# Attention and routed FFN on 8 cores: v computed with q and k of its block, a new order of each slot, and loads in order of need

### Which function is being tuned?

```python
x = x + attention(layernorm(x))   # x: 16 x 2048 x 1024, f32; H = 8, K = 64
x = x + ffn(layernorm(x))

# attention: q, k, v reshaped to (B, H, C, .), so a head is 256 whole rows
q = (x @ Mq).reshape(B, H, C, K); k = (x @ Mk).reshape(B, H, C, K)
v = (x @ Mv).reshape(B, H, C, 128)
w = softmax(q k^T / 8, axis=2)    # over the queries i, for each key j
out = (w v).reshape(B, C, 1024)

# ffn: dense product, and a low-rank term of one of 4 experts (rank 1, 2, 4, 8)
base = x @ W.T
lw = softmax(l2norm(x @ Wp.T + bp) @ l2norm(sim) * exp(min(temp, CLAMP_MAX)))
ret = where(arange(4) == argmax(lw), lw, 0)
return base + sum_e ret[e] * (x @ Wd[e].T) @ Wu[e].T
```

### Which lines change?

- v of block t+1 is computed in slot t, with q and k (of blocks 0 and 1 in slot 0). VectorE copies it unscaled from PSUM to a bf16 buffer (vr), and in slot t+2 scales the copy into vs.
- The slot has a new order on all engines: statistics and keys first, then queries and v, with the output product spread from the second pair on and ended before the FFN. The ring of exponential tiles has 36 instead of 40.
- Slot 0 and the two last slots have orders of their own. In the last one, the products with W for block 15 go to PSUM banks that are free by then, ahead of its gates, and y of it is stored in four pieces.
- The transposes of block 0 come before the loads of the router's preparation, wv is asked for once they have landed, and the other weights once those of block 1 have. The transposes of block t+2 are issued in slot t (before: of block t+1).

```diff
+NE = 36
 PN = 286
...
-TURNS = ("V0", "V1", "V2", "ST", "V3", "P0", "P1", "K0", "K1", "Q0", "Q1", "R1",
-         "G", "R2", "F0", "F1", "F2", "F3")
+TURNS = ("ST", "K0", "K1", "Q0", "Q1", "U0", "U1", "U2", "U3", "V0", "V1", "P0", "P1",
+         "V2", "V3", "R1", "R2", "G", "F0", "F1", "F2", "F3")
+END = ((NBLK, "ST"), (NBLK, "P0"), (NBLK, "P1"), (NBLK, "G"), (NBLK, "F0"),
+       (NBLK, "F1"), (NBLK + 1, "ST"), (NBLK, "F2"), (NBLK, "F3"), (NBLK + 1, "P0"),
+       (NBLK + 1, "P1"), (NBLK + 1, "G"))
...
+            def store_last():
+                b = NBLK - 1
+                for u in range(4):
+                    e.wait_ge(d_y, 5 if u == 3 else u + 1)
+                    c0 = (b % 8) * 2048 + u * 512
+                    e.dma_start(dr[f"y{b // 8}"].ap()[:, c0:c0 + 512],
+                                x2[b % 2][:, u * 512:(u + 1) * 512]
+                                ).then_inc(y_out[b % 2], 16)
...
             load_tokens(0)
...
-            for t in range(-1, NBLK + 2):
-                load_tokens(t + 2)
+            transpose_h1(0)
+            load_tokens(1)
+            swap_k(-1)
+            transpose_h1(1)
+            load_tokens(2)
+            load_prep()
+            swap_k(0)
+            transpose_h1(2)
+            load_tokens(3)
+            for t in range(1, NBLK + 2):
                 load_residual(t - 1)
-                transpose_h1(t + 1)
                 swap_k(t)
-                store(t)
+                transpose_h1(t + 2)
+                load_tokens(t + 3)
+                if t <= NBLK:
+                    store(t)
+            store_last()
...
             e.dma_start(wk[:], dr["wk"].ap()).then_inc(W["wk"], 16)
             e.dma_start(wq[:], dr["wq"].ap()).then_inc(W["wq"], 16)
+            e.wait_ge(h_tr[0], 32)
             e.dma_start(wv[:], dr["wv"].ap()).then_inc(W["wv"], 16)
+            e.wait_ge(h_tr[1], 32)
             e.dma_start(wpd[:, :, 0:271],
...
-            def values(t, u):
-                b = t - 1
+            def values(t, u, b=None, name="V"):
+                b = t + 1 if b is None else b
...
                     if i < 16 and i % 4 == 0:
-                        read_out(e, t, f"V{i // 4}")
+                        e.wait_ge(d_vs, 4 * b + i // 4 + 1)
...
-            e.wait_ge(d_c, 4)
-            for t in range(-1, NBLK + 2):
+            def last_main(ot):
+                for d in range(DT):
+                    w0 = d * 1024 + ot * 128
+                    e.matmul(last_bank(ot)[:, 0:256], wwt[:, w0:w0 + 128],
+                             h2[:, d * 256:(d + 1) * 256], start=(d == 0), stop=False)
+            def last_up(ot):
+                e.matmul(last_bank(ot)[:, 0:256], wup[:, ot * 128:(ot + 1) * 128], gT[:],
+                         start=False, stop=True).then_inc(p_y, 1)
+            def slot(t):
                 scores(t, 0)
+                statistics(t)
+                keys(t, 0)
+                scores(t, 1)
+                output(t, 0, 2)
+                keys(t, 1)
+                scores(t, 2)
+                output(t, 2, 2)
+                queries(t, 0)
+                scores(t, 3)
+                output(t, 4, 2)
+                queries(t, 1)
+                scores(t, 4)
+                output(t, 6, 2)
                 values(t, 0)
-                scores(t, 1)
+                scores(t, 5)
+                output(t, 8, 2)
                 values(t, 1)
-                scores(t, 2)
-                values(t, 2)
-                statistics(t)
-                scores(t, 3)
-                values(t, 3)
-                output(t, 0, 2)
-                scores(t, 4)
-                output(t, 2, 5)
-                scores(t, 5)
-                output(t, 7, 5)
                 scores(t, 6)
-                output(t, 12, 2)
+                output(t, 10, 3)
                 project(t, 0)
                 scores(t, 7)
-                output(t, 14, 2)
+                output(t, 13, 3)
                 project(t, 1)
                 scores(t, 8)
-                keys(t, 0)
+                values(t, 2)
                 output(t, 16, 2)
                 scores(t, 9)
-                keys(t, 1)
+                values(t, 3)
                 output(t, 18, 2)
                 scores(t, 10)
-                queries(t, 0)
-                output(t, 20, 2)
+                output(t, 20, 5)
                 scores(t, 11)
-                queries(t, 1)
-                output(t, 22, 2)
+                gates(t)
+                output(t, 25, 5)
                 scores(t, 12)
-                if t == 0:
-                    prep_norm()
-                gates(t)
-                output(t, 24, 2)
+                output(t, 30, 2)
                 ffn(t, 0)
                 scores(t, 13)
-                if t == 0:
-                    prep_logits()
-                output(t, 26, 2)
                 ffn(t, 1)
                 scores(t, 14)
-                output(t, 28, 2)
                 ffn(t, 2)
                 scores(t, 15)
-                output(t, 30, 2)
                 ffn(t, 3)
+            e.wait_ge(d_c, 4)
+            keys(-1, 0)
+            keys(-1, 1)
+            queries(-1, 0)
+            queries(-1, 1)
+            scores(0, 0)
+            scores(0, 1)
+            scores(0, 2)
+            keys(0, 0)
+            scores(0, 3)
+            keys(0, 1)
+            scores(0, 4)
+            queries(0, 0)
+            scores(0, 5)
+            queries(0, 1)
+            scores(0, 6)
+            values(0, 0, 0, "U")
+            scores(0, 7)
+            values(0, 1, 0, "U")
+            scores(0, 8)
+            values(0, 2, 0, "U")
+            scores(0, 9)
+            values(0, 3, 0, "U")
+            scores(0, 10)
+            values(0, 0)
+            scores(0, 11)
+            values(0, 1)
+            scores(0, 12)
+            values(0, 2)
+            scores(0, 13)
+            values(0, 3)
+            scores(0, 14)
+            prep_norm()
+            scores(0, 15)
+            prep_logits()
+            for t in range(1, NBLK):
+                slot(t)
+            t = NBLK
+            statistics(t)
+            output(t, 0, 16)
+            project(t, 0)
+            project(t, 1)
+            output(t, 16, 16)
+            gates(t)
+            ffn(t, 0)
+            ffn(t, 1)
+            statistics(t + 1)
+            ffn(t, 2)
+            ffn(t, 3)
+            project(t + 1, 0)
+            project(t + 1, 1)
+            e.wait_ge(a_e, 32 * NBLK)
+            e.wait_ge(d_xo, 4 * NBLK)
+            for ot in range(5):
+                last_main(ot)
+            gates(t + 1)
+            last_main(5)
+            read_out(e, t + 1, "P1")
+            last_main(6)
+            read_out(e, t + 1, "G")
+            for ot in range(7):
+                last_up(ot)
+            last_main(7)
+            last_up(7)
...
-            def values(t, u):
+            def values(t, u, b=None, name="V"):
+                b = t + 1 if b is None else b
+                if not is_block(b):
+                    return
+                tt, s = u // 2, u % 2
+                if u == 0 and b >= 2:
+                    e.wait_ge(d_vs, 4 * (b - 1))
+                e.wait_ge(p_v, 4 * b + u + 1)
+                e.tensor_copy(vr[b % 2][:, tt, s * 512:(s + 1) * 512],
+                              bank(t, f"{name}{u}")[:]).then_inc(done(t, f"{name}{u}"), 1)
+            def scale_values(t, u):
                 b = t - 1
                 if not is_block(b):
                     return
@@ -663,13 +790,17 @@
                     e.wait_ge(d_sr, b + 1)
                     if b:
                         e.wait_ge(p_o, 32 * b)
-                e.wait_ge(p_v, 4 * b + u + 1)
+                if b == 0:
+                    read_out(e, 0, f"U{u}")
+                else:
+                    read_out(e, b - 1, f"V{u}")
                 j0 = tt * 8 + s * 4
+                c = slice(s * 512, (s + 1) * 512)
                 e.tensor_tensor(
-                    vs[tt][:, s * 512:(s + 1) * 512].rearrange("p (a b) -> p a b", b=128),
-                    bank(t, f"V{u}")[:].rearrange("p (a b) -> p a b", b=128),
+                    vs[tt][:, c].rearrange("p (a b) -> p a b", b=128),
+                    vr[b % 2][:, tt, c].rearrange("p (a b) -> p a b", b=128),
                     srec[:, j0:j0 + 4].unsqueeze(2).broadcast_to([128, 4, 128]),
-                    op=ALU.mult).then_inc(done(t, f"V{u}"), 1)
+                    op=ALU.mult).then_inc(d_vs, 1)
...
+            def add_last(first, count, src):
+                xv = x2[(NBLK - 1) % 2][:, first * 256:(first + count) * 256]
+                e.wait_ge(p_y, first + count)
+                e.tensor_tensor(xv.rearrange("p (a b) -> p a b", b=256),
+                                xv.rearrange("p (a b) -> p a b", b=256),
+                                src.rearrange("p (a b) -> p a b", b=512)[:, :, 0:256],
+                                op=ALU.add).then_inc(d_y, 1)
+            def slot(t):
```

(221 more changed lines are left out.)

### Where does the old version spend its time?

How to read it: one execution, slowest core, us unless ns; L and a number is a source line. 1 busy time by engine, 2 the same in 40 slices (tenths; PEclk the granted TensorE clock), 3 DMA queues, 4 the chain that set the end, 5 groups by cost and what they waited for, 6 DMA issues and landing times.

```text
span 953.4 us, 16572 instructions; the slowest of 8 cores (950.0 to 953.4 us)
## 1 busy us (share of the span) xinstructions
PE 819.2 (86%) x5165; PEld 440.8 (46%) x5256; DVE 380.7 (40%) x655; ACT 606.2 (64%) x1284; POOL 136.5 (14%) x108
## 2 busy tenths in 40 slices
PE   0036798999999999999999999999999999998956
PEld 0022534454545555454545454555545454544544
DVE  2102112444454453635344445445363534243632
ACT  0008678777777677767677777767776767677100
POOL 2000001212121212111021212121211102021320
PEclk9996789999999999999999999999999999999987
DMA  9963030304050412214050505041221403020211
GB/s 181 175 113 78 12 111 18 105 13 155 12 156 12 133 35 92 64 48 119 13 155 12 155 13 156 12 133 34 93 64 50 118 12 111 13 89 2 89 45 44
DMA packets 48562, 72.51 MB, mean 76 GB/s; under 512 B 36192, under 2 KB 37472, under 8 KB 43744
## 3 DMA queue, kind: packets, MB, share of 16 engines
q1 hardware_dynamic: 46432, 64.28, 23.1%
q0 software_dynamic: 2048, 7.17, 4.8%
HBM read 49.26 MB, written 16.78 MB: 69 GB/s over the span
## 4 chain that ended last, share of the span: by engine, by line
PE 70%; DVE 10%; issue 7%; ACT 6%; SPq 3%; DMA 3%; POOL 0%; DVEq 0%; ACTq 0%; POOLq 0%
PE ps_m L432 12%; PE ps_m L551 12%; PE ps_x L417 11%; PE ps_o L454 10%; PE ps_o L452 9%; PE ps_m L520 6%; ACT s_E L913 4%; SPq L321 3%; DMA s_h1T<-s_h1tok 2%; DVE s_lm L777 2%; PE ps_m L504 2%; PE ps_m L486 2%; DVE s_bnst L710 2%; DVE s_x L751 2%; DVE s_win L783 2%
## 5 line engine op out<-in xcount | busy, mean ns | idle before, releaser
L913 ACT ACTIVATE s_E<-ps_x 128x1024 bf16<-128x1024 f32 x512 | 521.0, 1023 | 208.5 <-PE ps_x L419 206.4
L454 PE MATMUL ps_o<-s_E,s_vs 128*128 128x512 bf16 x512 | 194.0, 379 | 6.4 <-issue 4.7
L452 PE MATMUL ps_o<-s_E,s_vs 128*128 128x512 bf16 x450 | 171.4, 381 | 0.5 <-DVE s_x L751 0.5
L551 PE MATMUL ps_m<-s_h,s_wwt 128*128 128x256 bf16 x1024 | 131.0, 275 | 7.7 <-ACT s_qn L971 7.7
L432 PE MATMUL ps_m<-s_wv,s_h1T 128*128 128x512 bf16 x483 | 118.6, 384 | 3.3 <-issue 2.2
L504 PE MATMUL ps_m<-s_h1T,s_wk 128*128 128x256 bf16 x512 | 65.4, 284 | 63.2 <-DMA s_h1T<-s_h1tok 63.2
L551 PEld LDWEIGHTS ps_m<-s_h,s_wwt 128*128 128x128 bf16 x1024 | 100.0, 99 | 36.1 <-issue 13.8
L417 PE MATMUL ps_x<-s_qn,s_ks 64*128 64x512 bf16 x256 | 98.7, 386 | 16.1 <-ACT s_E L913 14.6
L417 PE MATMUL ps_x<-s_qn,s_kn 64*128 64x512 bf16 x256 | 101.1, 395 | 7.4 <-ACT s_E L913 6.4
L913 ACT ACTIVATION_READ_ACCUMULATOR s_E<-ps_x 128x1 f32 x512 | 102.6, 200 | 0.0
L419 PE MATMUL ps_x<-s_qn,s_ks 64*128 64x512 bf16 x256 | 101.3, 396 | 0.0
(11 more groups left out here) (96 smaller groups left out, 780.1 us busy)
## 6 DMA issues: line engine op xcount, KB each, us to landing
s_xtok<-xn SPq DMA_DIRECT2D x32, 512.0 KB, 6.2
s_x<-xt SPq DMA_DIRECT2D x16, 1024.0 KB, 6.6
y<-s_x SPq DMA_DIRECT2D x16, 1024.0 KB, 4.6
s_ks<-s_kn SPq DMA_DIRECT2D x32, 128.0 KB, 2.4
s_wv<-wv POOLq DMA_DIRECT2D x1, 2048.0 KB, 35.4
s_wwt<-wwt POOLq DMA_DIRECT2D x1, 2048.0 KB, 55.1
s_wk<-wk POOLq DMA_DIRECT2D x1, 1024.0 KB, 17.6
s_x<-wpn SPq DMA_DIRECT2D x1, 1024.0 KB, 17.3
```

The lines of the kernel that those rows point to most:

```text
L452: e.matmul(ps_o[:, 0:512], w, et[:, 0:512], start=(i % 16 == 0), stop=(i % 16 == 15))
L454: e.matmul(ps_o[:, 512:1024], w, et[:, 512:1024], start=(i % 16 == 0), stop=(i % 16 == 15)).then_inc(p_o, 1)
L551: e.matmul(out[:, o * 256:(o + 1) * 256], wwt[:, w0:w0 + 128], h2[:, d * 256:(d + 1) * 256], start=(d == 0), stop=False)
L913: e.activation(etile(g), ps_x[g % 2][:], AF.Exp, bias=0.0, scale=SCALE, accum_out=spart[b % 2][:, i:i + 1]).then_inc(a_e, 1)
```

### What were the times without the change?

| what | us |
|---|---|
| median of 3 runs (954.03 to 954.56) | 954.37 |
| profiled execution, slowest core | 954.89 |
| its span (the cores: 950.0 to 953.4) | 953.4 |
| TensorE matmul busy | 819.2 (86%) |
| ScalarE busy | 606.2 (64%) |
| VectorE busy | 380.7 (40%) |
| GpSimd busy | 136.5 (14%) |
| v of a quarter block, 8 matmuls, in the chain of waits | 1.83 |
| from one exponential to the next in slot 0, while nothing else holds it | 1.00 |

### What did the forecast say?

The prediction took TensorE to bound the steady part and the gain to lie at the two ends: 954 - 39 + 2 - 3 - 7 - 5 - 16 = 886 us, range 868 to 908.

### Faster or slower?

The edit saved 5.5% of the run time.

The changed kernel takes 902.2 us instead of 954.4: a ratio of 0.9452, 95% interval 0.9434 to 0.9471, or 52 us. The direction of the forecast was right, its 886 us were 16 us too low, and 902 lies inside its range.

What follows compares the result with a forecast made beforehand.

Steps and rivals of the forecast that it cites:

- first matmul at 24 us: Start: with only wk and wq beside the transposes, the first matmul comes near 24 us instead of 63, a gain of 39.
- a loss of 2 to 3: Slot 0: takes over v of two blocks and some waits for later loads, 50 us instead of 47.5.
- a gain of 3 in slot 1: Slot 1: keeps its v, of block 2, and gains perhaps 3 us from a better clock.
- Middle slots: Slots 2 to 14: TensorE work unchanged, added copies on VectorE, near 51 us each instead of 51.56; 7 us over 13 slots.
- Slot 15: Slot 15: loses its v and falls from 46 us to ScalarE's pace, near 41; 5 us in the sum.
- The end: Last two slots: v gone, last block's chain under the matmuls of W, store in quarters; 53 us, a gain of 16.
- The strongest counter-case: Late transposes or v copies make TensorE wait 6 us in 14 slots, start held until 55 us: 962 us; slower 0.03.

### Why was the prediction right in direction and 16 us too low?

**The main cause of the measured outcome is the order of the loads.** Put into the old kernel alone, it took the time from 953.5 to 924.4 us, 29 of the 52 us; asking for all weights at once in the new kernel cost 25 us. The other 22 us are, by the traces, 14.4 in the last two slots, 9.3 in the middle slots and 2.1 in slot 15, less 3.4 that the new slots add at the start. Before, the first matmul stood at 63.2 us because the transposes of the first block shared the DMA engines with every weight. That these came from another engine's queue did not matter: with the six preparation loads moved behind the transposes, but all weights asked for at once on GpSimd's queue, the first matmul still stood at 54.3 us instead of 24.6, so 29.7 of the 38.6 us won there hang on the weights and 8.9 on the loads ahead in SyncE's own queue. The Trainium skill, "DMA: Bandwidth & Descriptors", section "Issuing engines are not separate DMA queues", says that transfers started by different engines run on the same DMA engines and interleave; these runs agree, with the 54.3 us. The prediction named this cause and its size (first matmul at 24 us), and both were right.

**The step that failed: from first keys to first scores, and on to the first store.** The prediction added to the first matmul's gain only "a loss of 2 to 3" for slot 0 and a gain of 3 in slot 1, 40 us in all for the start; 26.9 were measured. In effect it took the 10.4 us between first matmul and first scores of the old kernel (63.2 to 73.7) over unchanged. They became 18.3, because the swap of the keys' halves, two DMA copies of 128 KB that the first scores need, took 11.1 us beside wv, the 2 MB of weights for v: 8 us lost. It also expected slot 1 to gain 3 us by a better clock; the granted clock of slots 1 and 2 was not better but lower, 0.95 against 0.97, and the two took 98.8 us instead of 98.2 for matmuls of the same kinds: nothing gained, 3.6 us off.

Were the 8 us a wait that a better place for wv would take away? Moving wv alone did not. With wv asked for after the swap, the first scores came at 33.0 us, but the transposes of block 1 then met wv, TensorE waited 13.3 us for them, and the kernel took 906.7 to 907.6 us. With wv asked for after those too, the first scores came at 35.6 us, TensorE waited 5.4 us for wv, and the kernel took 902.9 us, the same as the change. The wait moves to whatever meets wv or follows it. In the first 60 us of the changed kernel the DMA engines move 11.1 MB at 185 GB/s and are busy for 0.99 of the time. It is tempting to say that the sum of those bytes now bounds the start, but one of these runs speaks against it: with wv behind the transposes of both blocks the engines were busy for 0.80 of the same 60 us, so they stood empty for some 11 us more, and yet slot 0 ended only 1.9 us later. An order that uses this empty stretch, with the later loads held until wv has landed, was not tried, so whether the 8 us can be won stays open.

**Slot 0** was predicted at 50 us and took 50.7. It does v of two blocks, 14.6 us of matmuls (8 times 1.83), that the old kernel did in slots 1 and 2. In the new kernel as a whole the early part is only 3.4 us longer than in the old kernel with the new loads alone, where TensorE stood still between exponentials (11.9 us of such waits by 125 us); and its clock in slot 0 was 0.84, against 0.66 before and 0.61 with the loads alone.

**Middle slots** were predicted near 51 us and took 50.78, 9.3 us less over twelve. The forecast counted 7 us over thirteen and gave no mechanism, so that this term came out near is luck. It is not v: TensorE does the same work per slot, and VectorE gets more. The old order had VectorE take the keys out of PSUM behind 2.9 us of statistics, so the queries, which use the same bank, waited (0.6 us). Moving just these two copies ahead of the statistics, in the old order with the new loads, brought a slot from 51.56 to 50.91 us, and the kernel from 924.4 to 917.1 (from 0.9695 to 0.9597 of the old kernel's time in its own series).

**Slot 15** was predicted to fall by 5 us to ScalarE's pace, 41 us, and fell by 2.1 to 44.7. TensorE's work there fell to 38.4 us, but it waited 3.8 us for exponentials and 2.4 for the scaled v. By the order of the slot its first part is paced by ScalarE and its last, the FFN with four large products, by TensorE, so the sum is longer than either engine's total: TensorE's last wait for an exponential is over by 830 us, and from there to the end of the slot it is busy for 16.6 of 16.6 us. That was read from the trace and not tried.

**The end** was predicted at 53 us and took 54.1. With the last two slots put back into the order of the others it took 60.4, and 68.4 before: some 8 us come with the missing v (7.3 us of matmuls), 6.3 with the overlap and the store in four pieces, which that run did not separate. Of the waits for the gates, 4.1 us in the slot order, 0.9 is left behind the products with W; 4.7 us for the last block's second norm, 3.4 for the scaled v and 1.4 for GpSimd's sums remain.

**The sum of the misses**, each a forecast gain less the measured one: 7.9 (the swap beside wv), 3.6 (slot 1), 1.2 (slot 0, 3.2 us longer instead of 2), 0.4 (first matmul), 2.9 (slot 15) and 1.6 (the end, 14.4 instead of 16), less 2.3 (middle slots, 9.3 instead of 7), are 15.3, which is what the span fell short of the forecast 68 us (52.7). **The strongest counter-case**, transposes or copies that would make TensorE wait in each slot, did not come: in a middle slot TensorE waits 1.1 us for an exponential and for nothing else of over 0.2 us. Its 962 us was not the sum of its own terms either: 14 times 6 us and the 31 us of a first matmul at 55 instead of 24, on top of 886, are 1001.

### What carries over to other kernels?

At a start, list by need what the first matmuls, the first swap and the next block require, and let later loads wait on the landing of earlier ones, whichever queue they are in; but moving one load alone may only move the wait: wv behind the first swap cost 5 us, and behind the next block's transposes it changed nothing. Where two tenants share a PSUM bank, look at what the engine that empties it does just before: two copies moved past 2.9 us of statistics gave 0.65 us in every middle slot. Work that can go from a full stretch to one where TensorE waits for ScalarE is nearly free there: with two blocks' v moved there the start was 3.4 us longer, slot 15 2.1 us and the end some 8 us shorter.

### What did the runs show of the hardware that was not expected?

A small transfer was slowed several times over beside a large one: a copy of 128 KB for the swap of keys, 2.6 us in the middle of the kernel, took 11.1 us beside the load of wv, and a pair of transposes that was issued in 2.6 us ahead of that load took 14.9 us to issue beside it. And scaling v from the bf16 copy in SBUF took VectorE 0.69 us for 128 x 512, the same as scaling from f32 in PSUM did (0.692 us); the copy, 0.690 us, is a pure addition of 44 us. VectorE is busy for 45% of the span, and in a middle slot no wait of TensorE of over 0.2 us is for it; what it costs was not tried by itself.
